# The last unit's second product in four pieces, two of them 128 columns wide, with shifts, a mask and tiles in another order

**Trace summary.** One profiled execution on the slowest core, in us unless ns is written; L12 is line 12 of the kernel. 1 busy time (PEld: TensorE's weight loads), 2 busy tenths in 40 slices (PEclk: granted clock), 3 DMA queues, 4 the chain that ended last, 5 costly groups with the idle time before them and its releaser, 6 DMA issues.

```text
span 452.7 us, 7102 instructions
## 1 busy us (share of the span) xinstructions
PE 445.0 (98%) x2048; PEld 370.8 (82%) x2048; DVE 321.8 (71%) x757; ACT 237.1 (52%) x451; POOL 255.8 (57%) x213
## 2 busy tenths in 40 slices
PE   8999999999999999999999999999999999999994
PEld 7888888888888888888888888888888888888884
DVE  3756767777676777767777677676767677776885
ACT  4745446465553735646365463744556465463561
POOL 2683548565483664747457373773638655482642
PEclk9999999999999999999999999999999999999999
DMA  7920103304052131411213130131302404011031
GB/s 257 413 93 5 48 1 105 130 0 140 0 161 75 41 100 30 155 46 46 93 46 139 46 103 36 55 132 45 139 0 93 139 0 139 1 51 43 2 116 70
DMA packets 11251, 37.71 MB, mean 83 GB/s; under 512 B 1248, under 2 KB 1760, under 8 KB 11232
## 3 DMA queue, kind: packets, MB, share of 16 engines
q1 hardware_dynamic: 11088, 37.36, 23.4%
q10 hardware_dynamic: 144, 0.13, 0.1%
HBM read 29.10 MB, written 8.39 MB: 83 GB/s over the span
## 4 chain that ended last, share of the span: by engine, by line
PE 94%; DVE 3%; issue 1%; DMA 1%; ACT 1%; POOLq 0%; POOL 0%; DVEq 0%
PE ring L313 47%; PE zt L313 37%; PE fin L313 10%; DVE rel_lo L819 1%; DMA wqk_sb<-wqk 1%; DVE xo L909 1%; DVE ring L843 0%; DVE stats L921 0%; DVE shift L937 0%; ACT rel_hi L561 0%; ACT sq L615 0%; DVE zt_lo L819 0%; DVE meanvar L927 0%; POOLq L86 0%; POOL rstd L729 0%
## 5 line engine op out<-in xcount | busy, mean ns | idle before, releaser
L737 POOL TENSOR_TENSOR sqsum<-sqsum,sq 128x512 f32<-128x512 f32 x112 | 145.5, 1299 | 162.2 <-ACT sq L615 161.8
L561 ACT ACTIVATE rel_hi<-ring 128x512 fp32r<-128x512 f32 x128 | 76.4, 597 | 191.4 <-DVE ring L843 191.3
L819 DVE TENSOR_TENSOR rel_lo<-ring,rel_hi 128x512 fp32r<-128x512 f32 x128 | 88.4, 691 | 83.9 <-ACT sq L615 78.6
L843 DVE TENSOR_TENSOR ring<-ring,adj_sb 128x512 f32<-128x512 f32 x128 | 88.6, 693 | 27.9 <-PE ring L313 27.1
L313 PE MATMUL ring<-y_hi,xt_hi 128*128 128x512 f32 x256 | 99.8, 390 | 0.0
L313 PE MATMUL ring<-y_hi,xt_lo 128*128 128x512 f32 x256 | 99.7, 389 | 0.0
L313 PE MATMUL ring<-y_lo,xt_hi 128*128 128x512 f32 x256 | 99.6, 389 | 0.0
L313 PE MATMUL zt<-rel_hi,xn_hi 128*128 128x512 f32 (+1 forms) x256 | 99.0, 387 | 0.2 <-DVE rel_lo L819 0.2
L313 PE MATMUL zt<-rel_hi,xn_lo 128*128 128x512 f32 (+1 forms) x256 | 98.7, 386 | 0.0
L313 PE MATMUL zt<-rel_lo,xn_hi 128*128 128x512 f32 (+1 forms) x256 | 98.7, 386 | 0.0
L615 ACT ACTIVATE sq<-ring 128x512 f32<-128x512 f32 x112 | 66.4, 593 | 0.0
(11 more groups left out here) (63 smaller groups left out, 496.6 us busy)
## 6 DMA issues: line engine op xcount, KB each, us to landing
xo<-x SPq DMA_DIRECT2D x16, 512.0 KB, 3.4
out<-xo SPq DMA_DIRECT2D x15, 512.0 KB, 2.6
raw<-xT SPq DMA_DIRECT2D x14, 512.0 KB, 4.1
raw<-x SPq DMA_DIRECT2D x14, 512.0 KB, 3.4
adj_sb<-adj SPq DMA_DIRECT2D x8, 512.0 KB, 8.2
raw<-xT SPq DMA_DIRECT2D x4, 256.0 KB, 4.6
wqk_sb<-wqk SPq DMA_DIRECT2D x2, 256.0 KB, 2.8
out<-xo SPq DMA_DIRECT2D x3, 128.0 KB, 1.9
```

The costliest lines, as they stand in the source:

```text
L561: return nc.scalar.activation(dst, src, ACT.Copy)
L737: nc.gpsimd.tensor_tensor(sqsum[h][:, :], sqsum[h][:, :], sq[(ADDS * h + j - 1) % 2][:, :], ALU.add).then_inc(added, 1)
L819: return nc.vector.tensor_tensor(dst, src, hi.bitcast(F32), ALU.subtract)
L843: nc.vector.tensor_tensor(t, t, adj_sb[:, j, (k % 2) * HALF:(k % 2 + 1) * HALF], ALU.mult).then_inc(masked, 1)
```

**Old kernel.**

- time, median of 3 runs: 453.88 us
- the profiled execution's own time: its span: 452.7 us
- TensorE busy: 445.0 us (98%), 2048 matmuls
- VectorE busy: 321.8 us (71%)
- ScalarE busy: 237.1 us (52%)
- GpSimd busy: 255.8 us (57%)
- chain that ended last: PE 94%, DVE 3%, issue 1%, DMA 1%, ACT 1%
- granted clock of TensorE: 1.00 in each of the stretches asked for, 0 to 7.3 and 436.9 to 446.9 us

**Task.**

```python
q = jnp.einsum('bnd,ed->bne', neuron_states, Wq)
k = jnp.einsum('bnd,ed->bne', neuron_states, Wk)
v = jnp.einsum('bnd,ed->bne', neuron_states, Wv)
rel = jnp.einsum('bnd,bmd->bnm', q, k)
rel = adjacency.T[None, :, :] * rel
rel = rel / jnp.linalg.norm(rel, axis=2, keepdims=True)
return jnp.einsum('bnm,bmd->bnd', rel, v)
...
x = _layernorm(x + _L0_gnn_ref(x, adj, L0_gnn_Wq, L0_gnn_Wk, L0_gnn_Wv), axis=-1)
```

**Change tried.** The last piece of the second product is cut once more: the piece of 256 columns for row tiles 2 and 3 becomes two of 128 columns, each with its own PSUM tile (`fin[0]`, `fin[1]`). On TensorE the pieces 0 and 1 are interleaved in another order, piece 2 is done whole and piece 3 to block 3 ahead of the projections of tiles 0 and 1, the rest of piece 3 follows, and tile 2 is projected in full ahead of tile 3. Piece 3 waits for the norm's column sums, as it takes their bank. On VectorE, mask 5 of the last unit moves in between the two halves of the statistics of the unit before; the shift of the unit two before moves ahead of `spread_sums`; the shift of the unit before becomes a multiplication of the mean by -1 on VectorE and a product with `rstd` on GpSimd; and the work on tiles 2 and 3 at the end is in another order.

```diff
--- before.py
+++ after.py
@@ -182,6 +182,7 @@
         var_done = sem("var_done")
         rstd_done = sem("rstd_done")
         shift_done = sem("shift_done")
+        minus_mean_done = sem("minus_mean_done")
         normalised = sem("normalised")
         last_normalised = sem("last_normalised")
 
@@ -217,15 +218,15 @@
 
 
 
-        LAST_PIECES = ((0, 0, HALF), (1, 0, D), (1, D, HALF))
-
-        def zt_part(t, i, c=slice(None)):
+        LAST_PIECES = ((0, 0, HALF), (1, 0, D), (1, D, D + P), (1, D + P, HALF))
+
+        def zt_part(t, i):
             d, n0, n1 = LAST_PIECES[i]
-            return t[:, d, n0:n1][:, c]
+            return t[:, d, n0:n1]
 
         def zt_last(i):
             d, n0, n1 = LAST_PIECES[i]
-            return (zt[0], zt[1], fin[0])[i][:, 0:n1 - n0]
+            return (zt[0], zt[1], fin[0], fin[1])[i][:, 0:n1 - n0]
 
         colsum = fin[1][:, 0:COLS]
 
@@ -426,6 +427,10 @@
                     if i == 2:
 
                         pe.wait_ge(x_added, LAST * NT - 2)
+                    elif i == 3:
+
+                        pe.wait_ge(x_added, LAST * NT)
+                        pe.wait_ge(normsq_done, LAST * QB + QB)
                     else:
                         pe.wait_ge(zt_lo_done, LAST * KT - 1 + i)
                 d, n0, n1 = LAST_PIECES[i]
@@ -498,8 +503,8 @@
                 rel_x(u, k, 0)
                 scores(u, k, 4)
                 finish(p, 0)
+                rel_x(u, k, 1)
                 finish(p, 1)
-                rel_x(u, k, 1)
                 scores(u, k, 5)
                 rel_x(u, k, 2)
                 finish(p, 2)
@@ -534,20 +539,18 @@
                 scores(u, k, 6)
                 last_rel_x(0, 3)
                 scores(u, k, 7)
-                for m in (4, 5, 6):
-                    last_rel_x(0, m)
-                for m in (3, 4, 5, 6):
-                    last_rel_x(1, m)
-                last_rel_x(0, 7)
-                last_rel_x(1, 7)
-                for m in range(6):
+                for i, m in ((0, 4), (0, 5), (1, 3), (1, 4), (1, 5), (0, 6), (1, 6), (0, 7), (1, 7)):
+                    last_rel_x(i, m)
+                for m in range(MT):
                     last_rel_x(2, m)
+                for m in range(4):
+                    last_rel_x(3, m)
                 last_finish(0, 0, KT)
                 last_finish(1, 0, KT)
-                last_rel_x(2, 6)
-                last_rel_x(2, 7)
+                for m in range(4, MT):
+                    last_rel_x(3, m)
+                last_finish(2, 0, KT)
                 for d in range(KT):
-                    last_finish(2, d, d + 1)
                     last_finish(3, d, d + 1)
 
             first_y()
@@ -696,7 +699,7 @@
                     split_tile(u, k, j)
                 for n in range(NT):
                     normalise(u - 1, (k - 1) % BODY, n)
-                for i in range(3):
+                for i in range(4):
                     split_zt_part(i)
                 for n in range(NT - 1):
                     if n in (0, 2):
@@ -798,6 +801,11 @@
                 inverse_norm(u - 1, (k - 1) % BODY)
                 add_square(u, k, 4)
                 inverse_deviation(u - 1, (k - 1) % BODY, 0, NT, u)
+                h = (k - 1) % 2
+                pool.wait_ge(rstd_done, u)
+                pool.wait_ge(minus_mean_done, 1)
+                nc.gpsimd.tensor_tensor(shift[h][:, :], shift[h][:, :], rstd[h][:, :],
+                                        ALU.mult).then_inc(shift_done, 1)
                 for j in (5, 6, 7):
                     add_square(u, k, j)
                 inverse_norm(u, k)
@@ -858,9 +866,9 @@
                 dve.wait_ge(zt_hi_done, w * KT + (d + 1))
                 to_lo(zt_lo[:, d, :], zt[d][:, :], zt_hi[:, d, :]).then_inc(zt_lo_done, 1)
 
-            def zt_split_part(i, c=slice(None)):
+            def zt_split_part(i):
                 dve.wait_ge(zt_hi_done, LAST * KT + (i + 1))
-                to_lo(zt_part(zt_lo, i, c), zt_last(i)[:, c], zt_part(zt_hi, i, c)).then_inc(zt_lo_done, 1)
+                to_lo(zt_part(zt_lo, i), zt_last(i), zt_part(zt_hi, i)).then_inc(zt_lo_done, 1)
 
             def column_sums(w, kw):
 
@@ -1034,8 +1042,8 @@
                 fold_sums(p, 1)
                 mask(u, k, 3)
                 rel_split(u, k, 2)
+                shift_of(u - 2, k)
                 spread_sums(p)
-                shift_of(u - 2, k)
                 mask(u, k, 4)
                 rel_split(u, k, 3)
                 rel_split(u, k, 4)
@@ -1047,13 +1055,16 @@
                     wait_stats(p, n + 1)
                     tile_aggr(p, kp, n)
                     tile_aggr(p, kp, n + 1)
+                    if n == 0:
+                        mask(u, k, 5)
                 variance(p, kp, 0, NT)
-                mask(u, k, 5)
+
+                nc.vector.tensor_scalar_mul(shift[kp % 2][:, :], meanvar[kp % 2][:, :, 0],
+                                            -1.0).then_inc(minus_mean_done, 1)
                 mask(u, k, 6)
                 rel_split(u, k, 5)
                 mask(u, k, 7)
                 rel_split(u, k, 6)
-                shift_of(p, kp)
                 rel_split(u, k, 7)
 
                 column_sums(u, k)
@@ -1061,26 +1072,25 @@
                     move_sums(u, i)
                     fold_sums(u, i)
                 spread_sums(u)
-                zt_split_part(0)
-                zt_split_part(1)
+                for i in range(3):
+                    zt_split_part(i)
                 add_main(u, k, 0)
                 tile_stats(u, k, 0)
                 add_main(u, k, 1)
                 wait_stats(u, 0)
                 tile_aggr(u, k, 0)
                 tile_stats(u, k, 1)
-                for n in range(2):
-                    zt_split_part(2, slice(n * P, (n + 1) * P))
                 wait_stats(u, 1)
                 tile_aggr(u, k, 1)
+                zt_split_part(3)
                 variance(u, k, 0, 2)
                 add_main(u, k, 2)
                 tile_stats(u, k, 2)
-                last_shift(0, 2)
-                add_main(u, k, 3)
                 wait_stats(u, 2)
                 tile_aggr(u, k, 2)
                 variance(u, k, 2, 3)
+                add_main(u, k, 3)
+                last_shift(0, 2)
                 tile_stats(u, k, 3)
                 last_shift(2, 3)
                 wait_stats(u, 3)
```

**Forecast.** TensorE was taken to bound the kernel in the last unit, so the pieces' cost adds to the end: 453.9 + 8.0 - 0.8 = 461.1 us. It predicted 461.0 us, in a range of 452.9 to 461.8 us.

**After the run.** About level: a run takes 0.29% more time than it did.

The changed kernel took 455.5 us (median of 8 runs, 455.21 to 456.0) beside 454.06 us for the kernel before (8 runs, 453.81 to 454.62). The ratio is 1.0029 with a 95% interval of 1.002 to 1.0038, so the change made the kernel slower by 0.9 to 1.7 us. The direction was forecast and the size was not: 455.5 us lies inside the range of 452.9 to 461.8 us, but 5.5 us from the 461.0 us forecast.

The account below looks back on a forecast made before the run.

Parts of the forecast that it names:

- the price of a 128-column matmul: Last unit's pieces on TensorE: 48 float32r matmuls likeliest cost about 0.227 us each, 10.9 us together, 8.0 us more.
- case in between: Last unit's pieces on TensorE: weight loads set a floor near 0.11 us, costing 2.4 us more, for about 455.5 us.
- case at the fast end: Last unit's pieces: cost by columns plus a fixed part, 0.067 us each, 0.3 us more; gain 1.3 us, giving 452.9 us.
- 0.8 us of gains: Last unit: 0.8 us given back by TensorE's vanished rel_lo wait, tile 2 handed over sooner and smaller conversions.
- the wait for rel_lo: TensorE ahead of block 6 or 7, last unit: 0.23 us can vanish with the earlier mask 5 and the moved shift.
- handing over tile 2 sooner: End of kernel: tile 3's add stands behind tile 2's work on VectorE; the new order was allowed 0.4 us of gain.
- smaller conversions: End of kernel, tiles 2 and 3: another 0.2 us of gain allowed.

**Why the prediction was wrong, and what made the kernel slower.**

**The main cause.** The last piece of the last unit's second product, 24 matmuls of 256 columns, became 48 of 128 columns. A matmul of 256 columns took 0.12 us and one of 128 columns 0.11 us, so the pieces took 5.27 us instead of 2.87, 2.40 us more, at a place where TensorE sets the end. With the narrow pieces and their order of the work on tiles 2 and 3 alone the kernel was 1.0 to 2.0 us slower than before. With one piece of 256 columns and the order of tiles 2 and 3 that goes with it, and all the rest of the change kept, the timing could not tell it from before (ratio 1.0004, interval 0.9995 to 1.0013). What holds a narrow matmul at 0.11 us goes by the columns of its weights. In series of matmuls put behind the changed kernel, 192 and 128 moving columns both took 0.110 us, and 128 moving columns with weights of 32 columns took 0.060 us. Narrower weights also mean fewer rows written, but the rows of the weight loads point to the load itself: where the next loads follow a wait in the kernel before, they start 0.11 us apart, though the matmuls are 512 columns wide.

```profile
435.77 0.19 PEld L313 LDWEIGHTS zt<-rel_hi,xn_hi 128*128 128x128 f32 x1 [0.37 <-DVE rel_lo L819]
435.88 0.19 PEld L313 LDWEIGHTS zt<-rel_lo,xn_hi 128*128 128x128 f32 x1
```

**The step that failed: the price of a 128-column matmul.** The prediction took 0.227 us, four times the cost per column, because the only matmuls of that width in the trace of before, float32 ones at the start, took 0.236 us each. (That is the length of their merged row over 16. Their starts stand 0.21 us apart.) They differ from the pieces in type, and at the same width float32r took 0.110 us. With 0.110 us in place of 0.227 the term is 2.4 us and not 8.0, and these 5.6 us are as much as the distance between the 461.1 us of the sum and the 455.5 us measured. The prediction named the right mechanism as a case in between, a floor near 0.11 us by the weight load, with 455.5 us, but put the number on another case. The two rows above, from the trace of before, would have spoken for that floor. Its case at the fast end, 0.067 us for 128 columns, had the price too low, as it left the load out. So the range held the time while the predicted loss of about 7 us was five times the real one.

That the case in between meets 455.5 us to the tenth is in part luck. It counts the same 0.8 us of gains as the forecast, where the traces show 1.78 us (0.72 + 0.44 + 0.09 + 0.53), and it leaves out 0.23 us that another part of the change costs. The medians of the timing also lie 0.5 us further apart than the traces can place.

**Which waits vanish.** The prediction gave 0.23 us for the wait for rel_lo, the figure printed at the row. The same matmuls took 0.72 us less. The printed wait counts only a part of a gap: two 512-column matmuls that start 0.23 us apart without a wait stood 0.34 and 0.63 us apart, which is 0.51 us more. The other 0.21 us come right behind each wait, where the second matmul starts 0.33 or 0.34 us after the first and not 0.23 us. Two waits for zt_lo, 0.44 us together, had not been named at all. The first is hidden now, since the 36 narrow matmuls ahead of the first projection take 3.97 us, and zt_lo arrives meanwhile. The second is hidden because all of tile 2 is projected ahead of tile 3, whose zt_lo comes last. With one piece of 256 columns instead, the same order of mask 5, the shifts and the first two pieces shortened the last stage, from block 4 of the second product to tile 3's norm, by 0.30 us and not by 0.7. TensorE then waited 0.6 us for zt_lo, where it had been 0.19 us. VectorE takes zt_lo behind the norm's column sums, those wait for GpSimd, and they began just 0.30 us sooner (3.90 against 4.20 us behind block 4).

**The tail.** The prediction allowed 0.6 us for handing over tile 2 sooner and for smaller conversions. From the last matmul of tile 3's projection to its norm it became 0.53 us shorter (2.88 against 3.41 us), so the size was right and the place was not. It was 2.88 or 2.89 us in each of the four kernels with the new order on tiles 2 and 3, and 3.41 or 3.42 us in the four with the old one. Tile 3's add still starts as late behind its projection as before (0.87 us, before 0.89), since VectorE still goes through tile 2 first. The gain lies behind the add. VectorE takes tile 2's variance ahead of tile 3's add now, so the statistics of tile 3 start 0.50 us behind the add and not 0.67, and GpSimd's result for tile 2 is there when VectorE wants it. The statistics of tile 3 are aggregated 0.47 us after they start, where it had been 0.82 us with a wait of 0.33 us for GpSimd in between. The rows of before:

```profile
448.06 0.42 DVE L921 BATCH_NORM_STATS2 stats<-xo 128x6 f32<-128x256 f32 x1
448.80 0.16 DVE L943 SCALAR_TENSOR_TENSOR shift<-meanvar,rstd 128x1 f32<-128x1 f32 x1 [0.33 <-POOL rstd L729]
448.88 0.17 DVE L927 BATCH_NORM_AGGREGATE meanvar<-stats 128x2 f32<-128x6 f32 x1
...
449.91 0.41 DVE L950 TENSOR_SCALAR xo<-xo,meanvar,rstd 128x256 f32<-128x256 f32 x1 [0.67 <-POOL rstd L729]
```

**What was overlooked.** In units 1 to 14 the change also moves block 1 of the second product in between the projections of tiles 0 and 1. This swap was not priced. In thirteen units it lengthens the stretch from the unit's first product with g (`ring<-xt_hi,g_hi`) to its second by 0.03 us (11.64 against 11.61 us), and in one, the last of them, it saves 0.18 us. Measured in sum it costs 0.23 to 0.25 us. It was so in each of the four kernels that had it, and in none of the four without.

**The sum, as the traces have it.** 2.40 - 0.72 - 0.44 - 0.09 - 0.53 + 0.23 = +0.85 us, and +0.94 us with the 0.09 us by which the stretch behind tile 3's norm was longer. The start of the kernel, up to unit 1's first product with g, was 0.14 us shorter, but it varies by 1.0 us from one trace to the next. The timing says 0.9 to 1.7 us. Counted from that product to the end of the span, the traces put each kernel inside its interval: the change at +0.94 us, the narrow pieces alone at +1.5 us (1.0 to 2.0), the change without the swap at +0.8 us (0.4 to 1.2), and the swap alone at +0.3 us (-0.1 to 0.7). The 0.5 us between the +0.94 us and the 1.4 us of the medians may lie in the start or in the timing; that wasn't tested. The cause of the 0.03 us in each unit stays open too.

**What to carry to other kernels.**

To cut a product finer costs next to nothing (0.24 us for two matmuls of 256 columns, 0.227 us for one of 512) only while a matmul's moving columns take longer than the load of its weights. Here that ended between 256 and 192 columns, and a piece of 128 columns was at almost full price (0.11 against 0.12 us). Where the weights are 128 columns, leave such a piece wide and split only the conversions that follow, as the kernel before did. For a matmul of a width that the trace doesn't have, bound its price from rows of the same type, not from rows of the same width. And read a wait from the distance between two starts less what it is without a wait, and then ask what the next wait will be once this one is gone.

**What the runs showed of the hardware that was not expected.**

The granted clock fell during the series of narrow matmuls behind the changed kernel. Each row has the stretch, its length, the busy time of PE, PEld, DVE, ACT and POOL, then the granted clock, the DMA share and GB/s.

```profile
458.90:461.00 2.10, 2.10 (x21) 2.10 (x20) 0.00 (x0) 0.00 (x0) 0.00 (x0) 1.00 0.03 8
461.50:462.90 1.40, 1.40 (x15) 1.40 (x15) 0.00 (x0) 0.00 (x0) 0.00 (x0) 1.00 0.00 0
463.40:468.90 5.50, 5.50 (x29) 5.50 (x28) 0.00 (x0) 0.00 (x0) 0.00 (x0) 0.50 0.00 0
473.70:474.00 0.30, 0.30 (x8) 0.30 (x8) 0.00 (x0) 0.00 (x0) 0.00 (x0) 1.00 0.00 0
```

At 128 columns the clock stayed at 1.00, which is 2.4 GHz. It fell to 0.50, or 1.2 GHz, when TensorE had done some twenty matmuls of 64 columns behind those of 192 and 128, although PE shows as busy throughout. It came back before 473.7 us. In the change itself it was 1.00 over the 36 narrow matmuls (439.7 to 443.4 us), so the clock has no part in the result. In the stretch at 0.50 a matmul of 32 columns started 0.21 us after the one before it, where one of 64 columns with weights of the same width had taken 0.11 us before the clock fell. So matmuls still narrower than those of this change may pay for their width a second time. No run here shows it inside a kernel.
